# Sigmoids as exp(-softplus(-z)) on ScalarE in place of reciprocals on VectorE, and the LayerNorm product as a ScalarE scale and shift

## The edit

The two sigmoids are computed as exp(-softplus(-z)), with softplus(u) = max(u, log(1 + exp(min(u, 40)))). VectorE makes the min and the max, ScalarE the Exp, the Ln and the last Exp; the four reciprocals and the two adds of 1 are gone. The LayerNorm's product (x - mean) * rstd becomes an activation with scale rstd and bias -mean * rstd on ScalarE, and VectorE makes only the bias (`shift`, 128x4).

```diff
@@ scalar
+            def xn_stage(s, par):
+                act.wait_ge(shift_ready, s + 1)
+                for j in range(NT):
+                    last = act.activation(xn[par][:, j, :], xs[par][:, j, :], ACT.Identity, bias=shift[:, j:j + 1],
+                                          scale=rstd[:, j:j + 1])
+                last.then_inc(xn_ready, 1)
...
             def r_stage(s):
                 act.wait_ge(r_filled, s + 1)
-                need(act, rone_done, s)
-                act.activation(r_exp[:, :], MI[:, :], ACT.Exp, scale=-1.0).then_inc(rexp_ready, 1)
+                act.activation(r_neg[:, :], MI[:, :], ACT.Copy, scale=-1.0).then_inc(rneg_ready, 1)
+
+            def r_log_stage(s):
+                act.wait_ge(rmin_ready, s + 1)
+                act.activation(r_exp[:, :], r_exp[:, :], ACT.Exp).then_inc(rexp_done, 1)
+                act.wait_ge(rexp_done, s + 1)
+                act.activation(r_exp[:, :], r_exp[:, :], ACT.Ln, bias=1.0).then_inc(rlog_ready, 1)
+
+            def r_sig_stage(s):
+                act.wait_ge(rsoft_ready, s + 1)
+                act.activation(r_sig[:, :], r_neg[:, :], ACT.Exp, scale=-1.0).then_inc(rsig_done, 1)
...
-            def f_stage(s):
-                act.wait_ge(ffn_ready, s + 1)
-                act.activation(f_exp[:, :], ffn[:, :], ACT.Exp, scale=-1.0).then_inc(fexp_ready, 1)
+            def f_log_stage(s):
+                act.wait_ge(fmin_ready, s + 1)
+                act.activation(f_exp[:, :], f_exp[:, :], ACT.Exp).then_inc(fexp_done, 1)
+                act.wait_ge(fexp_done, s + 1)
+                act.activation(f_exp[:, :], f_exp[:, :], ACT.Ln, bias=1.0).then_inc(flog_ready, 1)
+
+            def f_sig_stage(s):
+                act.wait_ge(fsoft_ready, s + 1)
+                act.activation(f_exp[:, :], f_exp[:, :], ACT.Exp, scale=-1.0).then_inc(fsig_done, 1)
...
@@ scalar, run
                     if nxt:
                         squares(nb, job(s, j, 0), 0)
+                    if j == 1:
+                        r_sig_stage(s)
                     if not (isinstance(s, int) and s == 0 and j == 0):
                         attT_stage(nb, g - 1)
...
                     if j == 0 and not last_s:
                         norm_stage(s + 1)
+                    if j == 1 and not last_s:
+                        xn_stage(s + 1, 1 - par)
+                    if j == 2:
+                        f_sig_stage(s)
                     if j == 2 and not last_s:
                         mix_stage(s + 1, 1 - par)
                     if nxt:
...
                     if j == 0:
                         k_stage(s)
+                        r_log_stage(s)
...
                     if j == 1:
-                        f_stage(s)
+                        f_log_stage(s)
@@ vector
-            def norm_stage(s, par):
+            def shift_stage(s):
                 dve.wait_ge(var_ready, s + 1)
                 dve.wait_ge(rstd_ready, s + 1)
-                for j in range(NT):
-                    last = dve.tensor_scalar(xn[par][:, j, :], xs[par][:, j, :], mean_var[:, j, 0:1],
-                                             rstd[:, j:j + 1], ALU.subtract, ALU.mult)
-                last.then_inc(xn_ready, 1)
+                dve.scalar_tensor_tensor(shift[:, :], mean_var[:, :, 0], -1.0, rstd[:, :], ALU.mult, ALU.mult)\
+                    .then_inc(shift_ready, 1)
...
-            def r_stage(s, half):
-                dve.wait_ge(rone_done, s + 1)
-                t = slice(half * HALF, (half + 1) * HALF)
-                dve.reciprocal(r_sig[:, t], r_sig[:, t]).then_inc(rsig_done, 1)
+            def r_min_stage(s):
+                dve.wait_ge(rneg_ready, s + 1)
+                dve.tensor_scalar(r_exp[:, :], r_neg[:, :], SOFTPLUS_LINEAR, None, ALU.min).then_inc(rmin_ready, 1)
+
+            def r_soft_stage(s):
+                dve.wait_ge(rlog_ready, s + 1)
+                dve.tensor_tensor(r_neg[:, :], r_neg[:, :], r_exp[:, :], ALU.max).then_inc(rsoft_ready, 1)
...
-            def f_stage(s, half):
-                if half == 0:
-                    dve.wait_ge(fexp_ready, s + 1)
-                    dve.tensor_scalar(f_exp[:, :], f_exp[:, :], 1.0, None, ALU.add).then_inc(fone_done, 1)
-                    dve.wait_ge(fone_done, s + 1)
-                t = slice(half * HALF, (half + 1) * HALF)
-                dve.reciprocal(f_exp[:, t], f_exp[:, t]).then_inc(fsig_done, 1)
+            def f_min_stage(s):
+                dve.wait_ge(ffn_ready, s + 1)
+                dve.tensor_scalar(f_exp[:, :], ffn[:, :], -1.0, SOFTPLUS_LINEAR, ALU.mult, ALU.min)\
+                    .then_inc(fmin_ready, 1)
+
+            def f_soft_stage(s):
+                dve.wait_ge(flog_ready, s + 1)
+                dve.scalar_tensor_tensor(f_exp[:, :], ffn[:, :], -1.0, f_exp[:, :], ALU.mult, ALU.max)\
+                    .then_inc(fsoft_ready, 1)
...
@@ vector, run
                     if j == 1:
                         if not last_s:
-                            norm_stage(s + 1, 1 - par)
-                        r_stage(s, 1)
+                            shift_stage(s + 1)
                         v_stage(s)
+                        f_min_stage(s)
                     if j == 2:
                         if not last_s:
                             xlo_stage(s + 1, 1 - par)
                             z_stage(s + 1)
-                        f_stage(s, 0)
+                        f_soft_stage(s)
                     if j == 3:
                         if not last_s:
                             mix_stage(s + 1, 1 - par)
-                        f_stage(s, 1)
...
+                    if j == 0:
+                        r_min_stage(s)
                     dve.tensor_tensor(att[b][CH:P, :, 0:CH], SCh[CH:P, :, 0:CH], kr[CH:P, :, 0:CH], ALU.mult)
...
                     if j == 0:
-                        r_stage(s, 0)
+                        r_soft_stage(s)
                     if j == 3:
                         silu_stage(s, par)
@@ gpsimd, run
                         if j == 0:
-                            pool.wait_ge(rexp_ready, s + 1)
-                            need(pool, ffn_ready, s)
-                            pool.tensor_tensor(r_sig[:, :], r_exp[:, :], ones[:, :].broadcast_to([P, T]), ALU.add)\
-                                .then_inc(rone_done, 1)
-                            pool.wait_ge(rone_done, s + 1)
+                            pool.wait_ge(vlo_ready, s * 6 + 2)
```

More of the change, by code:

```diff
@@ L31 @@
 CH = 64
+SOFTPLUS_LINEAR = 40.0
 BANK = 512
@@ L73, in build @@
         eps = sb("eps", [P, 2])
-        ones = sb("ones", [P, 1])
         scratch = sb("scratch", [P, 1])
@@ L93, in build @@
         rstd = sb("rstd", [P, NT])
+        shift = sb("shift", [P, NT])
         xn = pair("xn", [P, NT, D])
@@ L104, in build @@
         xk = sb("xk", [P, T])
+        r_neg = sb("r_neg", [P, T])
         r_exp = sb("r_exp", [P, T])
@@ L174, in build @@
         rstd_ready = sem("rstd_ready")
+        shift_ready = sem("shift_ready")
         xn_ready = sem("xn_ready")
@@ L190, in build @@
         r_filled = sem("r_filled")
-        rexp_ready = sem("rexp_ready")
+        rneg_ready = sem("rneg_ready")
+        rmin_ready = sem("rmin_ready")
+        rexp_done = sem("rexp_done")
+        rlog_ready = sem("rlog_ready")
+        rsoft_ready = sem("rsoft_ready")
         k_filled = sem("k_filled")
@@ L194, in build @@
         kact_ready = sem("kact_ready")
-        rone_done = sem("rone_done")
         rsig_done = sem("rsig_done")
@@ L198, in build @@
         ffn_ready = sem("ffn_ready")
-        fexp_ready = sem("fexp_ready")
-        fone_done = sem("fone_done")
+        fmin_ready = sem("fmin_ready")
+        fexp_done = sem("fexp_done")
+        flog_ready = sem("flog_ready")
+        fsoft_ready = sem("fsoft_ready")
         fsig_done = sem("fsig_done")
@@ L393, in k_stage @@
             def k_stage(s):
-                pe.wait_ge(rexp_ready, s + 1)
+                pe.wait_ge(rneg_ready, s + 1)
                 pe.matmul(MI[:, :], small_wT[:, D:2 * D], xk[:, :], start=True, stop=True).then_inc(k_filled, 1)
@@ L704, in _ @@
             norm_stage(0)
+            xn_stage(0, 0)
             xT_stage(0, 0)
@@ L844, in gate_stage @@
                     .then_inc(logg_ready, 1)
-            HALF = T // 2
-            def r_stage(s, half):
-                dve.wait_ge(rone_done, s + 1)
-                t = slice(half * HALF, (half + 1) * HALF)
-                dve.reciprocal(r_sig[:, t], r_sig[:, t]).then_inc(rsig_done, 1)
+            def r_min_stage(s):
[4 more added lines that the diff above has]
+                dve.tensor_tensor(r_neg[:, :], r_neg[:, :], r_exp[:, :], ALU.max).then_inc(rsoft_ready, 1)
             def v_stage(s):
                 dve.wait_ge(v_filled, s + 1)
-                dve.wait_ge(rsig_done, s * 2 + 2)
+                dve.wait_ge(rsig_done, s + 1)
                 dve.tensor_tensor(ffn[:, :], MI[:, :], r_sig[:, :], ALU.mult).then_inc(ffn_ready, 1)
```

(14 more changed lines are left out.)

## The computation

```python
xn = _layernorm(x, axis=-1)                 # (x - m) / sqrt(v + eps)
s = _L0_attn_ref(xn, ...)                   # RMS-normed q, k; softmax in a chunk; state across chunks; @ Wo.T
# the feed-forward part, silu(ffn(xn)):
xr = mu_r * x + (1.0 - mu_r) * x_prev
xk = mu_k * x + (1.0 - mu_k) * x_prev
r = jax.nn.sigmoid(jnp.einsum('btc,dc->btd', xr, W_r))
k = jnp.einsum('btc,dc->btd', xk, W_k)
out = r * jnp.einsum('btc,dc->btd', jnp.square(jax.nn.relu(k)), W_v)
g = jax.nn.silu(out)
x = x + s * g
```

## Baseline

| | before |
|---|---|
| median of 3 runs | 1137.85 us (1137.49 to 1142.07) |
| span of the profiled execution | 1133.6 us |
| PE busy | 1028.3 us (91%) |
| DVE busy | 938.1 us (83%) |
| ACT busy | 777.3 us (69%) |
| POOL busy | 573.4 us (51%) |
| chain that ended last | PE 51%, DVE 30%, issue 13%, POOL 2%, ACT 2% |

### Its profile

How to read it: one execution, slowest core, us unless ns; L and a number is a source line. 1 busy time by engine, 2 the same in 40 slices (tenths; PEclk the granted TensorE clock), 3 DMA queues, 4 the chain that set the end, 5 groups by cost and what they waited for, 6 DMA issues and landing times.

```text
span 1133.6 us, 22265 instructions
## 1 busy us (share of the span) xinstructions
PE 1028.3 (91%) x6780; PEld 863.2 (76%) x6780; DVE 938.1 (83%) x1833; ACT 777.3 (69%) x3097; POOL 573.4 (51%) x515
## 2 busy tenths in 40 slices
PE   6989898998889989898998989889898998999995
PEld 5678787887778777787776878778786886878874
DVE  5687888888698886988869988698986989888785
ACT  5867676785667856677666767667676676776761
POOL 4454645645345553455546446364463554555471
PEclk9999999999999998999999999999998999999998
DMA  4000000000000000000000000010100000000000
GB/s 119 1 10 1 29 1 29 1 10 20 3 29 1 19 10 3 29 1 29 1 3 29 1 29 1 3 29 1 29 1 2 29 1 20 1 20 1 2 19 10
DMA packets 29748, 16.38 MB, mean 14 GB/s; under 512 B 1464, under 2 KB 29504, under 8 KB 29632
## 3 DMA queue, kind: packets, MB, share of 16 engines
q1 hardware_dynamic: 29632, 14.89, 4.6%
HBM read 10.69 MB, written 4.19 MB: 13 GB/s over the span
## 4 chain that ended last, share of the span: by engine, by line
PE 51%; DVE 30%; issue 13%; POOL 2%; ACT 2%; SPq 0%; DVEq 0%; DMA 0%; POOLq 0%; ACTq 0%
PE PJ L407 20%; PE OUT L451 8%; PE SC L573 6%; DVE xn L816 5%; PE SC L439 4%; DVE own L997 3%; DVE own L996 3%; PE OUT L458 3%; DVE r_sig L851 3%; POOL att L1162 2%; PE BK L430 2%; PE SC L430 2%; DVE own L1005 2%; DVE total L1026 2%; DVE p_q L965 2%
## 5 line engine op out<-in xcount | busy, mean ns | idle before, releaser
L686 ACT ACTIVATE wqk_in<-PJ 128x128 f32<-128x128 f32 x1024 | 269.1, 290 | 37.6 <-PE PJ L407 33.0
L686 ACT ACTIVATION_READ_ACCUMULATOR wqk_in<-PJ 128x1 f32 x1024 | 226.2, 221 | 0.0
L1162 POOL TENSOR_TENSOR att<-own,inv_total 64x512 f32<-64x512 f32 x64 | 94.8, 1481 | 212.4 <-DVE inv_total L1030 212.4
L407 PE MATMUL PJ<-w_hi,xT_hi 128*128 128x512 f32 x384 | 186.0, 484 | 15.9 <-issue 14.0
L1152 POOL TENSOR_TENSOR woT<-woT,decay 128x512 f32<-128x512 f32 x64 | 82.8, 1314 | 153.1 <-PE OUT L458 153.1
L407 PE MATMUL PJ<-w_hi,xT_lo 128*128 128x512 f32 x384 | 154.0, 401 | 0.0
L407 PE MATMUL PJ<-w_lo,xT_hi 128*128 128x512 f32 x384 | 153.6, 400 | 0.0
L1140 POOL TENSOR_TENSOR v_lo<-wv_in,v_hi 128x512 fp32r<-128x512 f32 x96 | 121.8, 1289 | 38.9 <-ACT v_hi L639 38.9
L1129 POOL TENSOR_TENSOR wo_in<-p_q,q_decay 128x512 f32<-128x512 f32 x96 | 111.8, 1185 | 53.3 <-DVE p_q L965 53.3
L451 PE MATMUL OUT<-attT,vp 128*128 128x128 f32 x1024 | 131.9, 283 | 0.0
L573 PEld LDWEIGHTS SC<-xT,p_q 128*128 128x128 f32 x1024 | 124.1, 192 | 7.3 <-ACT k_rms L750 1.1
(11 more groups left out here) (155 smaller groups left out, 2333.3 us busy)
## 6 DMA issues: line engine op xcount, KB each, us to landing
xs<-in_x SPq DMA_DIRECT2D x16, 256.0 KB, 2.8
y<-in_x SPq DMA_DIRECT2D x16, 256.0 KB, 2.8
out<-y SPq DMA_DIRECT2D x16, 256.0 KB, 2.3
wqk_in<-in_Wq SPq DMA_DIRECT2D x1, 512.0 KB, 4.4
wqk_in<-in_Wk SPq DMA_DIRECT2D x1, 512.0 KB, 5.7
wo_in<-in_Wo SPq DMA_DIRECT2D x1, 512.0 KB, 4.4
wv_in<-in_Wv SPq DMA_DIRECT2D x1, 512.0 KB, 5.7
ffn_in<-in_Wr SPq DMA_DIRECT2D x1, 64.0 KB
```

The source lines that it names most:

```text
L407: last = pe.matmul(pb[:, :], lhsT, rhs, start=(i == 0), stop=(i == len(hi_lo_pairs) - 1))
L686: last = act.activation(squared[:, k * HB + i, :], PJ[k % 2][:, i * D:(i + 1) * D], ACT.Square, accum_out=ssq[b][:, k * HB + i:k * HB + i ...
L1162: pool.tensor_tensor(att[b][CH:P, :, CH:P], own[b][CH:P, :, :], inv_total[b][CH:P, :].rearrange("p (h o) -> p h o", o=1) .broadcast_to([CH ...
```

## Timing with the edit

The edit cost 0.89% of the run time.

The changed kernel took 1149.5 us (1148.5 to 1150.2) against 1138.8 us (1137.5 to 1142.1, now with a fourth run); the ratio is 1.0089, with a 95% interval of 1.0065 to 1.0113. So it is slower by 0.9%.

What follows compares the result with a forecast made beforehand. VectorE was taken to set the pace in j = 0 and j = 1 and share j = 2, TensorE the rest; 0.3 plus 1.4 less 0.5 gave 1.2 us per sequence, some 18 us over 15 full sequences: 1120 us, range 1092 to 1139.

Steps and rivals of the forecast that it cites:

- VectorE loses some 8 us per sequence, ScalarE gains 4.3: Work per sequence: VectorE gives up 11.3 us, takes back an estimated 3; ScalarE gains about 4.3; most saving won't shorten the span.
- At most 2.2 us in j = 1 until the scores are the limit: Tile j = 1: scores ready at 607.04, VectorE begins `own` at 609.26; at most 2.2 us gained before TensorE limits.
- ScalarE takes part of the 2.2 us back; 1.4 us stay: Tile j = 1: ScalarE's r Exp, waiting for the max, stands ahead of transposed softmax and key norms; 1.4 us gain expected.
- 0.3 us in j = 0: Tile j = 0: a max replaces half the reciprocals, but ScalarE's Exp and Ln delay TensorE's eviction; 0.3 us gain.
- 0.5 us lost in j = 2, as the norms come 2.5 us later: Tile j = 2: ScalarE's new Exp, waiting for VectorE's max, pushes norms some 2.5 us later; about 0.5 us lost.
- The way to the other side: In j = 1 and j = 2 ScalarE's waits delay squares and evictions 2 us each; costs 1 us per sequence, 1154 us; slower 0.14.

## Afterwards

### Why the prediction was wrong

The forecast was a gain of 18 us, 1120 us in a range of 1092 to 1139; the measured time is 1149.5 us, 0.9% slower than before. Each sequence goes through four tiles, j = 0 to 3; the forecast's sum per sequence was a gain of 0.3 us in tile j = 0 and 1.4 in j = 1, less 0.5 in j = 2. VectorE sums the softmax once in each tile; from one of these sums to the next, in the median of the middle sequences, the measured steps to j = 0, 1, 2 and 3 changed by -0.01, -0.22, +1.07 and -0.31 us: a loss of 0.53 us in place of a gain of 1.2.

**The main cause.** The two new sigmoids go to and fro between ScalarE and VectorE (a min, Exp and Ln, a max, Exp), and each last Exp stands in ScalarE's in-order queue ahead of work that others need. In j = 2 ScalarE waits 2.15 us for the max, and VectorE waits 2.13 us for the norms of queries and keys, which stand behind the Exp and which VectorE needs before the mask. With only that Exp moved one tile later, the same work took 1121.65 us instead of 1149.5, and the step to j = 2 fell from 19.26 to 16.74 us. So the added load of ScalarE, which stayed, is not the cause. In j = 1 the r sigmoid's last Exp waits 1.70 us for its max ahead of the evictions (copies) of the transposed softmax, and TensorE, which needs these for its next product, stands 1.66 us; with only this one moved behind the evictions the kernel took 1129.4 us, and with r's Exp and Ln in j = 0 also moved, behind an eviction that TensorE waits for, 1121.2 us.

**The balance.** The LayerNorm on ScalarE alone is a gain: 1107.9 us against 1140.9, with the step to j = 1 down from 19.22 to 17.09 us. With the sigmoids added to that, the step is back at 19.00 (+1.91), j = 2 goes from 18.20 to 19.26 (+1.06) and j = 3 from 14.75 to 14.44 (-0.31). Together -2.13 + 1.91 + 1.06 - 0.31 = +0.53 us per sequence, the whole of the loss in a full sequence. The profile's span grew by 13.1 us: 9.6 in the 14 middle sequences (0.69 each in the mean), 1.7 in the first and 1.8 in the last. The two parts do not add: the sigmoids alone left the time as it was (1143.2 us, ratio 1.0019, 0.9998 to 1.0039), and with them in place the LayerNorm's move made the step to j = 1 longer, 18.50 to 19.00 us, where without them it made it 2.13 us shorter.

Point by point:

- *VectorE loses some 8 us per sequence, ScalarE gains 4.3.* Right: 122 us / 16 = 7.6 and 62.5 us / 16 = 3.9. The min, max and shift that came back were priced at 3 us and took 4.7 (0.42 and 0.64, 1.10 and 1.77, 0.74); against that the silu's add of 1, 1.30 us, went too and was not in the sum. Most of VectorE's saving off the path: right as well.
- *At most 2.2 us in j = 1 until the scores are the limit.* Borne out where it was read, at VectorE's arrival at the scores: the LayerNorm alone took 2.13 us out of the step. It is no bound on the whole step, which came down by 3.5 us, to 15.70, with both last Exps and the LayerNorm passes moved, 1.2 of them behind the mask. And the sigmoid moved the scores themselves.
- *ScalarE takes part of the 2.2 us back; 1.4 us stay.* This step failed, by its size; 0.2 us stayed. The r Exp ahead of the transposed softmax was named, but the 0.8 us set against it was less than half of what it gave back, 1.91 us. Two places make that up. With the last Exp behind the evictions the step is 17.76 in place of 19.00 us, and with the r sigmoid's Exp and Ln behind the eviction that TensorE waits 1.02 us for as well, 17.19: 1.24 and 0.57 of the 1.91. The last sequence, where no LayerNorm stands between, agrees: 16.15 us before, 17.85 after, then 16.82 and 16.23 with the same two moves, that is 1.03 and 0.59 of 1.70 us. The four LayerNorm passes, 1.65 us ahead of the fourth squares, hold the norms back too; VectorE waits 0.92 us for them, and that was not in the sum. But it is no part of the 1.91 us: with the LayerNorm alone VectorE waits as long, and 2.13 us were gained.
- *0.3 us in j = 0.* Not there: the step is 14.87 and 14.86 us. The saving at the end of that tile falls in the step to j = 1, where it was eaten. For j = 3 the sum had no term; 0.31 us were gained there.
- *0.5 us lost in j = 2, as the norms come 2.5 us later.* The mechanism was right, the size half. From VectorE's first gate instruction (`zb`) to the end of the norms 3.44 us became 6.22 (+2.78: the 2.15 us wait and the Exp's own 0.63), and to the mask 5.77 became 6.39 (+0.62). The other 0.4 us come behind the mask, where a small cast ahead of the next pass took 0.73 us against 0.29.
- *The way to the other side: ScalarE, in order behind VectorE's max in j = 1 and j = 2, holds back squares and evictions, 1154 us.* That is what happened, with waits of 1.70 and 2.15 us in place of 2 each, and a loss of 0.5 to 0.7 us per sequence in place of 1. It had been named and priced, and given a chance of 0.14.

The price of the LayerNorm pass itself was no surprise: it took 499 ns for 128 columns. The Trainium skill (*ScalarE: Activation LUTs*, What ACT_TABLE_LOAD costs) gives 186 ns plus 0.833 ns per column and about 93 ns for each pointer operand, an estimate of 479 ns with the two that it has here; the trace is 4% above it.

### What to carry to other kernels

An engine that works in order pays for a wait with everything that stands behind it, so a chain that goes between two engines is priced at each return by what is queued behind the waiting instruction, not by its own 0.6 us. Before moving work to a less busy engine, look at what stands behind its new place and who waits for that; an instruction whose result is wanted a tile later should stand where its input is long ready. And split a change that has two parts, and do not take their effects for a sum: here one part alone gained 2.7%, the other alone changed nothing clear of noise, and both together lost 0.9%. A move only helps while nothing else arrives later.

### What the runs showed of the hardware

Small VectorE passes can take several times as long while GpSimd is at work. One and the same pass on 128x16 elements (`res` from `rms` and `parts`) took 1.0 us in each of the 32 tiles of the changed kernel where it began during a GpSimd instruction, and 0.17 to 0.18 us in the 32 others. The bias `shift`, 128x4, took 736 ns in the mean; a like operation on 128x32 elements (`log_g`) took 192 ns. The silu's max took 1771 ns in the mean; in one tile j = 2 it began at 632.11 while GpSimd's `v_lo` ran from 630.86 to 633.37, and ended 0.54 us after that:

```profile
632.11 1.80 DVE L902 SCALAR_TENSOR_TENSOR f_exp<-ffn,f_exp 128x512 f32<-128x512 f32 x1
...
630.86 2.51 POOL L1179 TENSOR_TENSOR v_lo<-wv_in,v_hi 128x512 fp32r<-128x512 f32 x2
```

The Trainium skill (*SBUF — State Buffer*, Who interferes with whom) says that a VectorE instruction with two SBUF inputs contends with a GpSimd instruction that reads SBUF and that the second to issue waits for the first; the trace agrees with it in this stretch. The length of the max is part of ScalarE's 2.15 us wait; at the 0.68 us of the mask's pass it would end 1.1 us sooner, an estimate that no run tested. And it need not cost: with the Exp moved, the max was as long (1.81 us) and the kernel 28 us faster.
